# Scale search of a four-layer block on eight cores: split halves stacked across partitions, products in two column groups of 64, and a weight load in 16 pieces

**Trace summary.** The page is one execution under the profiler, slowest core; times in us unless marked ns, Lnnn a source line. Parts: engine busy times, 40 slices in busy tenths (PEclk is TensorE's granted clock), DMA queues, the critical chain, the costliest instruction groups (busy, mean ns, idle before and its releaser), DMA issues. The chain is left out here.

```text
span 1400.6 us, 14589 instructions; the slowest of 8 cores (1375.8 to 1400.6 us)
## 1 busy us (share of the span) xinstructions
PE 996.7 (71%) x4712; PEld 486.2 (35%) x4712; DVE 940.3 (67%) x1499; ACT 642.6 (46%) x1225; POOL 434.7 (31%) x377
## 2 busy tenths in 40 slices
PE   2467879885654877768997778889434868476668
PEld 0123334342221333323543334445233633244234
DVE  3757652665776698889686567777597877359430
ACT  2458653653653465546576444343123338433131
POOL 3511120220642344416452322100071059445000
PEclk9879987897878899988998989999867979778667
DMA  4500000000540000008400000000230024323000
GB/s 118 122 0 0 16 0 0 15 1 16 204 135 16 30 16 16 15 16 279 157 16 12 26 1 1 1 1 1 90 150 0 1 91 135 97 88 110 22 9 15
DMA packets 18829, 71.45 MB, mean 51 GB/s; under 512 B 2977, under 2 KB 4642, under 8 KB 15042
## 3 DMA queue, kind: packets, MB, share of 16 engines
q1 hardware_dynamic: 18754, 70.51, 15.9%
HBM read 69.98 MB, written 0.52 MB: 50 GB/s over the span
## 5 line engine op out<-in xcount | busy, mean ns | idle before, releaser
L278 POOL TENSOR_SCALAR ss_below<-ss_unit 128x1024 uint8<-128x1024 f32 x256 | 286.1, 1117 | 565.7 <-PE psum L301 498.7
L299 PE MATMUL psum<-ss_halves,ss_minus 128*128 128x512 f16 x1024 | 330.3, 406 | 121.8 <-ACT ss_error L331 101.8
L366 DVE TENSOR_REDUCE ss_errors<-ss_error 128x16 f32<-128x1024 f32 x256 | 300.4, 1211 | 51.8 <-ACT ss_error L331 46.6
L331 ACT ACTIVATE ss_error<-psum 128x512 f32<-128x512 f32 x512 | 277.8, 606 | 70.1 <-PE psum L301 52.1
L301 PE MATMUL psum<-ss_below,ss_add 128*128 128x512 fp8e4 x512 | 207.2, 405 | 0.0
L299 PEld LDWEIGHTS psum<-ss_halves,ss_minus 128*128 128x128 f16 x1024 | 94.5, 102 | 301.8 <-issue 223.4
L301 PEld LDWEIGHTS psum<-ss_below,ss_add 128*128 128x128 bf16 x512 | 52.8, 103 | 69.8 <-issue 16.2
L1680 PE MATMUL psum<-ident,qw_w 128*128 128x128 f32 x128 | 23.6, 352 | 48.3 <-DVE qw_w L1602 19.3
L1627 POOL TENSOR_SCALAR qw_clipped<-qw_level 128x2048 bf16<-128x2048 int8 x8 | 21.0, 2628 | 117.7 <-DVE qw_level L1649 117.6
L578 PE MATMUL psum<-gat_probs_t,gat_feat 128*64 128x512 f32 (+1 forms) x128 | 49.4, 535 | 11.0 <-ACT gat_sum_t L662 11.0
L1549 DVE MAX8 th_top<-th_work 128x8 f32<-128x512 f32 x80 | 54.8, 685 | 0.0
(11 more groups left out here) (410 smaller groups left out, 1894.7 us busy)
## 6 DMA issues: line engine op xcount, KB each, us to landing
ss_w<-in_w_quantised SPq DMA_DIRECT2D x16, 512.0 KB, 3.6
bf_whole<-in_d_w SPq DMA_DIRECT2D x8, 1024.0 KB, 8.1
qw_w<-in_w_quantised SPq DMA_DIRECT2D x8, 1024.0 KB, 15.5
lw_wq<-in_Wq SPq DMA_DIRECT2D x1, 4096.0 KB, 30.4
out_weights<-in_Wo SPq DMA_DIRECT2D x1, 4096.0 KB, 44.0
s_whole<-in_W0g SPq DMA_DIRECT2D x4, 1024.0 KB, 6.1
s_whole<-in_W1g SPq DMA_DIRECT2D x16, 256.0 KB, 2.7
lw_kcq<-in_w_kc_q SPq DMA_DIRECT2D x1, 3072.0 KB
```

The costliest lines, as they stand in the source:

```text
L278: self.nc.gpsimd.tensor_scalar(self.below[:, n % self.RING, :], self.unit[:, g % self.UNITS, :], -1.0 / (FIRST + s), QMAX, ALU.mult, ALU.a ...
L299: nc.tensor.matmul(acc, self.minus[:], self.halves[:, g % self.UNITS, half, at], start=(half == 0), stop=False)
L331: self.nc.scalar.activation(self.error[:, n % self.ERRORS, k * 512:(k + 1) * 512], self.psum[:, self.bank_of[2 * n + k], :], ACT.Square, b ...
L366: nc.vector.tensor_reduce(self.errors[:, g % 2, :, s], self.blocks(self.error[:, n % self.ERRORS, :]), AX.X, ALU.add).then_inc(self.summed, 1)
```

**Old kernel.**

| what | value |
|---|---|
| time, median of 3 runs | 1391.61 us (1388.82 to 1394.79) |
| the profiled execution's own time | 1402.42 us |
| its span on the slowest core (core 6) | 1400.6 us |
| TensorE matmul busy | 996.7 us (71%) |
| VectorE busy | 940.3 us (67%) |
| ScalarE busy | 642.6 us (46%) |
| GpSimd busy | 434.7 us (31%) |

**Computes.**

```python
def mse_quant_dequant(w):                       # layer 1 ffn, w_fc and w_proj
    wb = w.reshape(O, I // 64, 64)
    amax = jnp.max(jnp.abs(wb), axis=-1, keepdims=True)
    base = jnp.maximum(amax, 1e-08) / 15
    for s in np.linspace(0.4, 1.0, 16):
        scale = base * s
        deq = jnp.clip(jnp.round(wb / scale), -15, 15) * scale
        err = jnp.sum((deq - wb) ** 2, axis=-1, keepdims=True)
        # keep the scale with the least err
    ...
q_big = einsum('bshk,hkq->bshq', (hidden_q @ Wq.T).reshape(b, s, H, K), w_kc_q)   # layer 1 attention
q_r = einsum('bshq,hqr->bhsr', q_big, W_qr)
...
ctx_lat = einsum('bhsd,hkd->bshk', ctx_c, w_kc_kv)
out = ctx_lat.reshape(b, s, H * K) @ Wo.T
```

**Modification.** The two 16-bit halves of a group are written to a single buffer of 128 partitions, and four transfers, issued by ScalarE, place them in a new buffer `stack` so that partitions 0 to 63 hold the high halves and 64 to 127 the low halves of 64 rows of weights. The matrix `minus` becomes 128x64 with -1 twice in each column, so one product subtracts both halves. Each product now fills 64 rows of the accumulator; a half step has four products of 64 columns in place of three of 128. The unit of the next group, its halves and the choice of scales move to other slots. The latent weights are loaded in 16 pieces, and a piece is asked for when the one before the last has landed.

```diff
@@ pe_slot
-        pe.wait_ge(self.low_ready, g + 1)
+            pe.wait_ge(self.minus_ready, 1)
+        pe.wait_ge(self.stacked, 64 * (g + 1))
...
-            for half in range(2):
-                nc.tensor.matmul(acc, self.minus[:], self.halves[:, g % self.UNITS, half, at],
-                                 start=(half == 0), stop=False)
-            nc.tensor.matmul(acc, self.add[:, s, :], self.below[:, n % self.RING, at].bitcast(F8),
-                             start=False, stop=True).then_inc(self.differed, 1)
+            half = lambda row: slice(row * ROWS, (row + 1) * ROWS)
+            for row in range(2):
+                nc.tensor.matmul(acc[half(row), :], self.minus[:], self.stack[:, g % self.UNITS, row, at],
+                                 start=True, stop=False)
+            for row in range(2):
+                last = nc.tensor.matmul(acc[half(row), :], self.add[:, s, half(row)],
+                                        self.below[:, n % self.RING, at].bitcast(F8), start=False, stop=True)
+            last.then_inc(self.differed, 1)
@@ ScalarE
+    def stack_part(self, act, part, g):
+        act.wait_ge((self.high_ready, self.low_ready)[part], g + 1)
+        for row in range(2):
+            act.dma_start(self.stack[part * ROWS:(part + 1) * ROWS, g % self.UNITS, row, :],
+                          self.halves[row * ROWS:(row + 1) * ROWS, part, :]).then_inc(self.stacked, 16)
@@ act_slot
+        if at == 6 and g + 1 < self.GROUPS:
+            self.take_high(act, g + 1)
+        if at == 7 and g + 1 < self.GROUPS:
+            self.stack_part(act, 0, g + 1)
         if at == 10 and g + 1 < self.GROUPS:
-            self.take_high(act, g + 1)
+            self.stack_part(act, 1, g + 1)
@@ dve_slot
-        if at == 8 and g + 1 < self.GROUPS:
+        if at == 4 and g + 1 < self.GROUPS:
             self.build_unit(dve, g + 1)
-        if at == 12 and g + 1 < self.GROUPS:
+        if at == 7 and g + 1 < self.GROUPS:
             self.take_low(dve, g + 1)
-        if at == 5 and 1 <= g < self.GROUPS:
+        if at == 12 and 1 <= g < self.GROUPS:
             self.choose(dve, g - 1)
@@ latent_weights_stage
+        loads = [(kcq[:, c, :], w["w_kc_q"][:, c, :]) for c in range(QC)]
+        loads += [(wqr[:, c, :], w["W_qr"][:, c, :]) for c in range(QC)]
+        loads += [(wq[:, h:h + 4, :], w["Wq"][:, h:h + 4, :]) for h in range(0, H, 4)]
+        loads += [(kckv[:, h * C:(h + 8) * C], w["w_kc_kv"][:, h * C:(h + 8) * C]) for h in (0, 8)]
+        loads += [(wo[:, h:h + 4, :], w["Wo"][:, h:h + 4, :]) for h in range(0, H, 4)]
...
-                sp.dma_start(kcq[:], w["w_kc_q"]).then_inc(q_loaded, 16)
...
-                search.slots(search.sp_slot, sp, SLOTS)
+                for n, (tile, source) in enumerate(loads):
+                    if n >= 2:
+                        arrived(sp, n - 2)
+                    sp.dma_start(tile, source).then_inc(landed[n % 2], 16)
+                    search.slots(search.sp_slot, sp, 1)
+                search.slots(search.sp_slot, sp, SLOTS - len(loads))
```

More of the change, by code:

```diff
@@ L173 @@
 SUBNORMAL = 512.0
+ROWS = 64
 class ScaleSearch:
@@ L213, in __init__ @@
         self.shrink = st.sbuf("ss_shrink", [P, SHRINKS])
-        self.halves = st.sbuf("ss_halves", [P, self.UNITS, 2, GL], F16)
+        self.halves = st.sbuf("ss_halves", [P, 2, GL], F16)
+        self.stack = st.sbuf("ss_stack", [P, self.UNITS, 2, GL], F16)
         self.add = st.sbuf("ss_add", [P, SHRINKS, P], BF16)
-        self.minus = st.sbuf("ss_minus", [P, P], F16)
+        self.minus = st.sbuf("ss_minus", [P, ROWS], F16)
         self.consts = st.sem("ss_consts")
+        self.minus_ready = st.sem("ss_minus_ready")
         self.loaded = [st.sem(f"ss_loaded{k}") for k in range(2)]
@@ L223, in __init__ @@
         self.low_ready = st.sem("ss_low_ready")
+        self.stacked = st.sem("ss_stacked")
         self.rounds = st.sem("ss_rounds")
@@ L260, in sp_slot @@
             self.load(sp, 2)
-        if at == 9 and g + 3 < self.GROUPS:
+        if at == 6 and g + 3 < self.GROUPS:
             self.load(sp, g + 3)
@@ L269, in start_pool @@
             nc.gpsimd.memset(self.shrink[:, s:s + 1], self.shrinks[s])
-            nc.gpsimd.tensor_scalar(self.add[:, s, :], self.ident[:], -SUBNORMAL * (FIRST + s), None, ALU.mult)
-        nc.gpsimd.tensor_scalar(self.minus[:], self.ident[:], -1.0, None, ALU.mult).then_inc(self.consts, 1)
+            last = nc.gpsimd.tensor_scalar(self.add[:, s, :], self.ident[:], -SUBNORMAL * (FIRST + s), None, ALU.mult)
+        last.then_inc(self.consts, 1)
     def pool_slot(self, pool, n):
@@ L310, in take_high @@
         act.wait_ge(self.unit_ready, g + 1)
-        self.nc.scalar.activation(self.halves[:, g % self.UNITS, 0, :], self.unit[:, g % self.UNITS, :],
+        self.nc.scalar.activation(self.halves[:, 0, :], self.unit[:, g % self.UNITS, :],
                                   ACT.Copy).then_inc(self.high_ready, 1)
+    def stack_part(self, act, part, g):
[3 more added lines that the diff above has]
+                          self.halves[row * ROWS:(row + 1) * ROWS, part, :]).then_inc(self.stacked, 16)
     def start_act(self, act):
@@ L317, in start_act @@
         self.take_high(act, 0)
+        self.stack_part(act, 0, 0)
+        self.stack_part(act, 1, 0)
     def act_slot(self, act, i):
@@ L349, in take_low @@
     def take_low(self, dve, g):
-        k = g % self.UNITS
         dve.wait_ge(self.high_ready, g + 1)
-        self.nc.vector.tensor_tensor(self.halves[:, k, 1, :], self.unit[:, k, :], self.halves[:, k, 0, :],
+        self.nc.vector.tensor_tensor(self.halves[:, 1, :], self.unit[:, g % self.UNITS, :], self.halves[:, 0, :],
                                      ALU.subtract).then_inc(self.low_ready, 1)
@@ L356, in start_dve @@
         self.chain = Chain(dve, self.own)
+        self.nc.vector.scalar_tensor_tensor(self.minus[:], self.ident[:, 0:ROWS], -1.0, self.ident[:, ROWS:P],
+                                            ALU.mult, ALU.subtract).then_inc(self.minus_ready, 1)
         self.build_unit(dve, 0)
@@ L1122, in latent_weights_stage @@
         pair_rows = kcq[:, 0, 0:2 * D].rearrange("p (k d) -> p k d", k=2)
-        q_loaded = st.sem("lw_q_loaded")
-        wq_loaded = st.sem("lw_wq_loaded")
-        o_loaded = st.sem("lw_o_loaded")
+        landed = [st.sem(f"lw_landed{k}") for k in range(2)]
         small_mm = st.sem("lw_small_mm")
@@ L1134, in latent_weights_stage, with arrived @@
         PAIR, TURNED = 0, 2
+        loads = [(kcq[:, c, :], w["w_kc_q"][:, c, :]) for c in range(QC)]
+        loads += [(wqr[:, c, :], w["W_qr"][:, c, :]) for c in range(QC)]
+        SMALL_LOADS = len(loads)
+        loads += [(wq[:, h:h + 4, :], w["Wq"][:, h:h + 4, :]) for h in range(0, H, 4)]
+        KV_LOADS = len(loads)
+        loads += [(kckv[:, h * C:(h + 8) * C], w["w_kc_kv"][:, h * C:(h + 8) * C]) for h in (0, 8)]
+        loads += [(wo[:, h:h + 4, :], w["Wo"][:, h:h + 4, :]) for h in range(0, H, 4)]
+        def arrived(eng, n):
+            eng.wait_ge(landed[n % 2], 16 * (n // 2 + 1))
         def steps(fill, small_quarter, pair, turn, out):
@@ L1177, in small_quarter @@
                     if k == 0:
-                        pe.wait_ge(q_loaded, 32)
+                        arrived(pe, SMALL_LOADS - 2)
+                        arrived(pe, SMALL_LOADS - 1)
                     for h in range(k * QUARTER, (k + 1) * QUARTER):
@@ L1188, in pair @@
                         pe.wait_ge(small_ready, 1)
-                        pe.wait_ge(wq_loaded, 16)
+                    if p % 2 == 0:
+                        arrived(pe, SMALL_LOADS + p // 2)
                     wait(pe, pair_copied, p - 1)
@@ L1206, in out @@
                     if h == 0:
-                        pe.wait_ge(o_loaded, 32)
                         pe.wait_ge(qw_copied, PAIRS)
+                    if h % 8 == 0:
+                        arrived(pe, KV_LOADS + h // 8)
+                    if h % 4 == 0:
+                        arrived(pe, KV_LOADS + 2 + h // 4)
                     wait(pe, ow_copied, h - RING + 1)
```

**Effect.** The edit saved 1.3% of the run time.

| | before | after |
|---|---|---|
| time, median | 1393.2 us (4 runs) | 1372.77 us (4 runs, 1370.15 to 1376.45) |
| ratio after / before | | 0.9868, 95% interval 0.9833 to 0.9902 |
| span of the profiled execution, slowest core | 1400.6 us (core 6) | 1368.4 us (core 1) |
| TensorE / VectorE / ScalarE / GpSimd busy | 996.7 / 940.3 / 642.6 / 434.7 us | 939.8 / 936.0 / 639.1 / 436.8 us |

A forecast was written before the change was run, and what follows sets the result against it. The prediction took VectorE to bound the feed-forward and TensorE to lead where latent weights are folded. Stage gains of 32 us less 6 us of costs made a 26 us gain, to 1366 us (range 1342 to 1389).

The forecast's parts named there:

- 32 us from one pass in three taken off TensorE: Four search stages: gains of 12 us (latent weights), 9 (latent attention), 8 (graph attention) and 3 (feed-forward), 32 us together.
- The price of a half step: Search on TensorE: two passes instead of three, 0.65 to 0.43 us a half step, about 112 us less work.
- Most of that is off the path: Search: most of TensorE's 112 us saved isn't on the path; in the broadcast feed-forward it becomes longer waits.
- The feed-forward is bounded by VectorE, 3 us: Broadcast feed-forward: VectorE busy 19.79 of 20 us, TensorE already waiting 102 us for ScalarE; gain only 3 us.
- graph attention 8: Graph attention: 60 steps free 26 us on TensorE between chains of other engines, 8 us counted.
- latent weights 12: Folding of latent weights, where TensorE leads: about 40 steps save 17 us, ScalarE's load lets about 12 through.
- latent attention 9 us: Latent attention: the last 41 steps free another 18 us on TensorE, 9 us counted.
- the way to the other side: TensorE's clock falls: step 1.73 us instead of 1.30, 100 steps cost 43 us, about 1409 us; chance of slower 0.10.
- the first and third term: Stage gains: graph attention, 8 us counted of 26 freed; latent weights folded, about 12 us of 17 saved.
- The 16 loads are neutral: Latent weights' loads in 16 pieces: neutral, since the first products come after 18 slots, time enough for them.
- The costs, 6 us in all: 64 transfers issued by ScalarE, and VectorE's earlier wait for the high half: 6 us lost in all.

**Why the prediction was right, and which of its terms were not.**

The forecast was 1366 us (1342 to 1389), a gain of 26 us: 32 us from one pass in three taken off TensorE, less 6 us of costs. The measured time is 1372.8 us, ratio 0.9868 (0.9833 to 0.9902), a gain of 18 us. The main cause is the one that the forecast named. With three full-width passes put back and all else as changed, the kernel took 1390.9 us, ratio 0.9989 (0.9941 to 1.0037) to the kernel before: two passes instead of three are worth the difference of the ratios, 0.0121 of 1391.6 us or 17 us, give or take 8. That is about half of the 32 us priced. The total came out near because a gain that wasn't priced made up for it: the moved slots alone gained 9 us (ratio 0.9935, 0.9896 to 0.9975). Some luck is in that.

The 17 us compare the slowest cores, and hold a part that is clock. In three of the nine executions of the kernel with three passes that were compared, every core had a mean clock of at least 0.867, and it took 1377.5 to 1381.0 us, only some 7 us more than the changed kernel. In the other six some core had about 0.855, and it took 1389 to 1393 us.

- **The price of a half step, 0.65 to 0.43 us: right.** Two products of 64 columns start together and the next two 0.22 us later. Over 512 half steps that is 512 x 0.22 = 113 us at full clock.
- **Most of that is off the path: right, and less came free than thought.** 17 us were gained. With the pass as the only difference, TensorE's busy time in the four stages of the search fell by 44.5 us on core 1 (730.7 to 686.2), not by 113: at the lower clock what was left took longer.
- **The feed-forward is bounded by VectorE, 3 us: read too widely.** VectorE was busy 19.8 of 20 us in the stretch that the forecast went by, but 226.6 of 282 us over the whole stage (kernel before, core 1), and the pass gained 6.7 us there. Of TensorE's 102 us of waiting for a free bank, which the forecast placed in this stage, 60 us lie in it; they are summed over all stages.
- **The terms by stage (graph attention 8, feed-forward 3, latent weights 12, latent attention 9 us): three of four were off.** With the pass removed and everything else equal, the graph attention gained 0 us on average (307.1 and 307.1), the feed-forward 6.7 (278.4 to 271.7), the stage of the latent weights 0 on average (130.1 and 130.0), the latent attention 6.3 (228.3 to 222.0; it has 38 steps and not 41). These add up to 13 us, in a profiled execution with three passes that was one of the three short ones.
- **The clock was priced only as the way to the other side (100 steps at the lower level, 43 us), and is in fact part of the likeliest case.** This is the step that failed in the first and third term. In the graph attention the granted clock is 0.87 with three passes and 0.79 with two. Kernels with three passes took 315 to 322 us there on cores that had 0.80 or 0.81 (the kernel before, the one with the slots moved alone and the one with the loads in pieces alone); the changed kernel took 305 to 311 us at 0.78 to 0.81. From these rows the pass is worth an estimated 10 us at equal clock, near the forecast, and the lower clock takes them; holding the clock up in that stage was not tried. In the stage of the latent weights five of eight cores ran the small 32-bit products at the lower of the two levels (1.2 GHz; 5.3 to 5.4 us for 24 of them) and needed 135 to 136 us; the three that stayed at 2.4 GHz (2.89 us for 24) needed 121 to 122. Giving TensorE a useless third pass in the 18 steps ahead of those products brought all cores to 122 us and the kernel to 1361.6 us. More work made it 11 us faster. At the higher level the pass is thus worth 8 to 9 us in this stage (130.1 to 121 or 122), and not the 12 forecast; the rest of the way down from the 134 us of the kernel before came with the moved slots, which alone took the stage to 128.6.
- **The 16 loads are neutral: wrong as it was argued.** It looked only at when the weights are needed. Alone on the kernel before the pieces bring nothing (ratio 1.0021, 134.0 us in their stage), but putting the five large loads back in the changed kernel cost 12.4 us (1385.1 us). The four 128 KB transfers under way beside them took 16.5 us (median) and TensorE stood 13.5 us for them. The pieces protect what the same change had made dependent on transfers.
- **The costs, 6 us in all: not contradicted, and not clear of the noise.** Between the kernel with the slots moved alone (0.9935) and the one with three passes on stacked halves (0.9989) lie the transfers, their waits and the pieces: 0.0054 or 7.5 us, with an interval of about -1 to 16 us. How it divides isn't shown. The trace of the changed kernel has 9.9 us in which TensorE's products stood for stacked halves in the feed-forward (core 1), and 64 issues on ScalarE's queue of 0.60 us each at the median.
- **The moved slots weren't priced at all.** They are worth 9 us, half of the net gain. Without them the gain would have been about 9 us.

```profile
38.00:357.00 319.00, 248.92 (x866) 106.99 (x866) 185.20 (x340) 167.31 (x338) 65.19 (x60) 0.80 0.08 19
```
```profile
36.00:339.00 303.00, 228.43 (x866) 99.87 (x866) 188.65 (x340) 167.17 (x338) 66.33 (x60) 0.88 0.08 20
```

These two rows are the graph attention of the kernel before, on core 4 and on core 1 (length, busy time of PE, PEld, DVE, ACT, POOL, clock): the same instructions, VectorE and ScalarE busy within 4 us of each other, and 16 us between them with the clock.

Open: whether the clock alone accounts for the graph attention wasn't tried by holding it up there; what makes it fall there isn't shown; and the transfers' cost is a difference of two kernels within the noise, not a run of its own.

**What to carry to other kernels.**

Work taken from TensorE where other engines also bound the time gives little (17 of 113 us over the whole search here), and it can go with a lower clock for the heavy products that follow. Look at the granted clock where such a stretch ends, and if it falls, a few filler products there may pay (11 us here, tried in one place). A busy share read from one 20 us stretch doesn't stand for its stage. When a change turns a buffer into the target of a small transfer, check which large transfers are under way at that moment, and try splitting those. When slots are moved to make room for something new, price the moves too: they were half of the gain here.

**What the runs showed of the hardware.**

- TensorE stayed at the lower level through 20 us of unbroken work: from 650.7 to 670.7 us on core 1 of the changed kernel it was busy 10.00 of 10 us in both stretches, at a clock of 0.50.

```profile
650.70:660.70 10.00, 10.00 (x47) 8.36 (x48) 8.26 (x10) 1.20 (x2) 1.04 (x1) 0.50 0.79 221
660.70:670.70 10.00, 10.00 (x46) 7.36 (x43) 1.22 (x1) 1.20 (x2) 2.08 (x2) 0.50 0.93 331
```

- A transfer of 128 KB within SBUF, on a queue of its own, landed in 2.4 us at the median of all 64 in the changed kernel. The four beside loads of 512 or 1024 KB, two of which were under way at a time, took 5.1 us, and the four beside 13824 KB asked for at once took 16.5 us (medians, core 1).
- The issue of such a transfer took 0.60 us on ScalarE's queue at the median (0.47 to 1.12 us) in the changed kernel.
- Taking one full-width pass in three off the search went with a lower granted clock: 0.87 to 0.79 in the graph attention and 0.87 to 0.80 in the feed-forward, means over eight cores.
